# The low parts of nine experts' weights move from GpSimd to VectorE, spread over every sixth tile of a routed mixture-of-experts loop, and the first sorted rows are loaded ahead of the weights

## The chip, the cores and the metric

The kernel runs on one core of one Trainium2 chip. The metric is the device time of one execution in microseconds; the median of several runs is compared.

## The reference, cut to what matters

A block with an attention layer and a mixture-of-experts layer for 2048 tokens of width 256. Only the second is touched:

```python
logits = h @ router_w.T                       # 16 experts
probs = softmax(logits); top_vals, top_idx = top_k(probs, 4)
top_vals = top_vals / max(top_vals.sum(-1), 1e-9)
comb = zeros((N, 16)).at[arange(N)[:, None], top_idx].add(top_vals)
g = einsum('nh,ehi->eni', h, w_gate)          # 256 -> 176 for each expert
u = einsum('nh,ehi->eni', h, w_up)
y = einsum('eni,eih->enh', silu(g) * u, w_down)   # 176 -> 256
routed = einsum('enh,ne->nh', y, comb)
shared = silu(h @ sh_gate) * (h @ sh_up) @ sh_down
x = x + gb * (routed + sigmoid(h @ sh_gate_w) * shared)
```

All of it is float32.

## The kernel before, in words

Every large product is made of three products in a rounded format (fp32r): each operand is split into a high part (a rounding cast, on ScalarE) and a low part (the operand less its high part, on VectorE or GpSimd), and `product` adds low x high, high x high and high x low. So the weights of each of the 16 experts (128 x 1216 numbers, 608 KB) need a high and a low part in `w_ex` before the expert is used. `expert_high(e)` makes the high one and raises the semaphore `ex_high`; `expert_low(e)` makes the low one and raises `ex_low`.

The last stage handles the tokens sorted by expert. An earlier step scatters every chosen token's row into a DRAM table `xs`, in order of its expert and padded to tiles of 128 rows (`L1524`, on GpSimd, by indirect DMA). The loop then goes over 79 tiles (NTILE = 8192 / 128 + 15), and each tile belongs to one expert, whose number TensorE reads from a table (`expert(i)`, a register in `e_at[i]`). For tile i:

- SP loads its rows into a ring of 8 buffers, `xs_t` (`load_xs`, L1220); from tile 8 on it first waits until the add of tile i - 8 has landed.
- TensorE turns the rows (`turn_h`, L1348); ScalarE makes the high part `hs` (`h_high`, L1479), VectorE the low part (`h_low`, L1745) and, at once behind it, the row weights `w_col` with a small reduction of 128 x 16 numbers (L1749, output w_junk).
- `gate_up` on TensorE (six products, through L1178 to L1180), `silu_tile` on ScalarE (L1486), `act_mul` on VectorE (L1757), `turn_a` on TensorE (L1378), `a_high` on ScalarE (L1493), `a_low` on VectorE (L1762), `down_r` on TensorE (six products).
- `weigh_y` on VectorE (L1771) scales the result into `y_out`, and GpSimd adds it to the rows of one of three accumulators in DRAM by an indirect DMA (`add_rows`, L1536).

Each engine's order is written out by hand in its own block; only semaphores connect them. TensorE runs `turn_h(i + 2)`, `gate_up(i + 1)`, `turn_a(i)`, `down_r(i - 1)` in iteration i; VectorE runs `h_low(i + 2)`, `act_mul(i + 1)`, `a_low(i)`, `weigh_y(i - 1)`.

The first seven experts (0 to 6) are split during the shared expert's stage before the loop, the low parts on VectorE (L1705). Experts 7 to 15 (NPREX = 8 marks the border) are split inside the loop, one a tile, in its first tiles: the high part on ScalarE (L1464), the low part on GpSimd (L1529). Their raw weights lie in three buffers over the free `x_acc`, so the load of expert e waits for the low part of expert e - 3.

Of the kernel before, what the change touches and what calls it, by code (L numbers as in the profile page):

```python
# [32 lines left out]
E = 16  # L33
# [14 lines left out]
NPREX = 8  # L48
# [31 lines left out]
def build(nc, d):  # L80
    with ExitStack() as ctx:
# [1002 lines left out]
        with ExitStack() as ff:  # L1084
# [86 lines left out]
            xs_in = [sem(f"xs_in{b}", ff) for b in range(NXS)]  # L1171
            G_BANK, U_BANK, Y_BANK = 0, 2, 4
            NGT = NTG * NSH
            split_at = {6: 0, 9: 1, 12: 2, 15: 3, 18: 4, 20: 5, 22: 6}

            def product(out, lhs, rhs, start, stop):
# [23 lines left out]
            with nc.Block() as block:  # L1200
                @block.sync
                def _(sp):
# [5 lines left out]
                    def load_expert(e):  # L1208
                        s_in, n = stage_sem(e)
                        sp.dma_start(stage_of(e), d["w_ex"][e]).then_inc(s_in, 16)  # L1210
# [20 lines left out]
                    store_acc(3)  # L1231
                    sp.wait_ge(f["acc_set"], 16 * NTG)
                    sp.wait_ge(f["scattered"], 16 * NT * TOPK)
                    for t in range(3):
                        load_xs(t)
                        load_expert(NPREX - 1 + t)
                    for t in range(3, NTILE):
                        load_xs(t)
                        e = NPREX - 5 + t
                        if NPREX + 2 <= e < E:  # L1240
                            sp.wait_ge(f["ex_low"], e - 2)
                            load_expert(e)
                    out = d["out"].rearrange("(t p) n -> p t n", p=P)
                    for t in range(NTILE - NACC, NTILE):
                        wait_added(sp, t)
# [9 lines left out]
                def _(pe):  # L1255
# [102 lines left out]

                    def gate_up(i):

                        pe.wait_ge(f["ex_low"], min(i, E - 1) + 1)
                        pe.wait_ge(f["h_high"], i + 1)
                        if i >= 2:
                            pe.wait_ge(f["act_done"], i - 1)
                        out = psum[:, 2 + i % 2, 0:2 * I_MOE]
                        pe.wait_ge(f["h_split"], i + 1)
                        for k in range(KH):
                            ins = product(out, [hs[:, i % 2, part, k, :] for part in range(2)],
                                          [w_part(i, part, k * 2 * I_MOE, (k + 1) * 2 * I_MOE) for part in range(2)], k == 0, k == KH - 1)
                        ins.then_inc(f["gu_done"], 1)  # L1370
# [43 lines left out]
                def _(act):  # L1414
# [83 lines left out]
                    for i in range(NTILE):  # L1498
                        if i + 2 < NTILE:
                            h_high(i + 2)  # L1500
                        if i + 1 < NTILE:
                            silu_tile(i + 1)
                        a_high(i)
                        if NPREX - 1 <= i + 4 < E:
                            expert_high(i + 4)
                    for t in range(NTILE - NACC, NTILE):
                        wait_added(act, t)
                    for n in range(NTG):
# [2 lines left out]
                @block.gpsimd  # L1511
                def _(pool):
                    g = nc.gpsimd
                    g.iota(rows[:, :, ROW - 1].bitcast(U32), [[P, NT]], base=0, channel_multiplier=1).then_inc(f["id_in"], 1)
                    for half in range(2):
                        pool.wait_ge(f["var2"], half + 1)
                        rstd_half(half).then_inc(f["rstd2"], 1)
                    pool.wait_ge(f["id_in"], 1)
                    pool.wait_ge(filled, 16 * NFILL)
                    pool.wait_ge(f["idx_ready"], 1)  # L1520
                    for i in range(NT):
                        for j in range(TOPK):
                            c = i * TOPK + j
                            g.indirect_dma_start(xs[:], bass.IndirectOffsetOnAxis(ap=idx[:, c:c + 1], axis=0), rows[:, i, :], None).then_inc(f["scattered"], 16)  # L1524

                    def expert_low(e):

                        pool.wait_ge(f["ex_high"], e + 1)
                        g.tensor_tensor(w_ex[:, e, 1, :], stage_of(e), w_ex[:, e, 0, :].bitcast(F32), ALU.subtract).then_inc(f["ex_low"], 1)  # L1529

                    def add_rows(i):

                        pool.wait_ge(f["y_ready"], i + 1)
                        if i >= NACC:
                            wait_added(pool, i - NACC)
                        g.indirect_dma_start(acc[i % NACC][:], bass.IndirectOffsetOnAxis(ap=xs_t[:, i % NXS, ROW - 1:ROW].bitcast(U32), axis=0),  # L1536
                                             y_out[:, i % NY, :], None, compute_op=ALU.add).then_inc(f[f"added{i % NACC}"], 16)

                    pool.wait_ge(f["acc_set"], 16 * NTG)
                    for i in range(NTILE):  # L1540
                        if NPREX - 1 <= i + 5 < E:
                            expert_low(i + 5)
                        add_rows(i)
                    for t in range(NTILE - NACC, NTILE):
                        wait_added(pool, t)

                @block.vector
                def _(dve):
# [231 lines left out]
                    for i in range(NTILE):  # L1780
# [4 lines left out]
                        a_low(i)  # L1785
                        if i >= 1:
                            weigh_y(i - 1)
                    weigh_y(NTILE - 1)
                    for n in range(NTG):
                        dve.wait_ge(fin_in[n], 48)  # L1790
# [76 lines left out]
```

## Time and profile before

| | |
|---|---|
| median of 3 runs | 1328.72 us (1326.69 to 1332.74) |
| the profiled execution | 1330.82 us, span in the profile 1329.0 us |
| mean granted TensorE clock | 0.947 |
| TensorE busy in the span | 1183.8 us, 89% |
| VectorE busy | 991.7 us, 75% |
| ScalarE busy | 891.4 us, 67% |
| GpSimd busy | 561.4 us, 42% |

The span runs from the first to the last instruction; the execution's own time is 1.8 us longer. The shares are means over stages with different limits. The attention layer fills the time up to about 950 us, the router and the shared expert up to 1085, the loop over sorted tiles lies between 1085 and 1299 us, and the final sum and store end the span. Engine names in rows: PE is TensorE, DVE VectorE, ACT ScalarE, POOL GpSimd, SPq the SP engine's DMA issues. "[0.71 <-DVE y_out L1771]" behind a row is the engine's idle time just before it and what ended it.

### The profile page before, as it was taken

The page shows a single profiled execution, that of the slowest core. Times are in us where ns is not written, and L with a number is a line of the kernel's source. Part 1 is how long each engine was busy: PE and PEld are TensorE (multiplying, and loading weights), DVE is VectorE, ACT ScalarE, POOL GpSimd, SP SyncE. Part 2 cuts the span into 40 slices and gives each one's busy share as a digit, 9 for nine tenths or more (in the row PEclk, how much of TensorE's full clock was granted, in tenths as well). Part 3 has the DMA queues.
Part 4 walks back from the last instruction along what each step waited for, and adds up shares of the span by engine and source line. Part 5 has one row for each costly group of instructions (what it writes and reads, how often), then busy time and mean ns, then how long its engine had stood idle before and what let it go on. Part 6 is the DMA issues. An engine that isn't in the chain of part 4 may idle for free. (4 is left out here: it accounts for less than half of the span.)

```text
span 1329.0 us, 24420 instructions
## 1 busy us (share of the span) xinstructions
PE 1183.8 (89%) x7526; PEld 1025.5 (77%) x7526; DVE 991.7 (75%) x2455; ACT 891.4 (67%) x3196; POOL 561.4 (42%) x435
## 2 busy tenths in 40 slices
PE   4469999999999999999999999997679957899990
PEld 2248888888888888888888888886368856799890
DVE  5857888878888788887888778774985539866663
ACT  1338898989989889989898898884313324444440
POOL 4523433334333343333333333330117748866661
PEclk7788999999999999999999999998799978999995
DMA  7135111111111111111100000002005555677769
GB/s 234 32 126 167 38 29 36 29 36 35 32 36 29 35 34 33 36 30 34 38 6 3 1 1 1 1 1 78 2 10 193 172 183 144 114 120 120 116 104 268
DMA packets 79455, 90.97 MB, mean 68 GB/s; under 512 B 14177, under 2 KB 73826, under 8 KB 78946
## 3 DMA queue, kind: packets, MB, share of 16 engines
q1 hardware_dynamic: 61650, 66.64, 16.6%
q0 software_dynamic: 14448, 19.31, 8.7%
q10 hardware_dynamic: 3232, 3.46, 0.8%
q8 instruction: 65, 1.06, 0.3%
q14 instruction: 60, 0.49, 0.1%
HBM read 65.89 MB, written 40.66 MB: 80 GB/s over the span
## 5 line engine op out<-in xcount | busy, mean ns | idle before, releaser
L798 ACT ACTIVATE prob<-psum,nmx,rstd_q 128x256 f32<-128x256 f32 (+16 forms) x512 | 243.1, 521 | 0.0
L1055 POOL TENSOR_TENSOR prob<-prob,inv 128x512 f32<-128x512 f32 x64 | 83.1, 1299 | 293.9 <-DVE inv L921 293.9
L656 PE MATMUL psum<-w_split,h_now 128*128 128x512 f32 x384 | 158.8, 414 | 8.4 <-DVE h_now L976 7.9
L1059 POOL TENSOR_TENSOR rstd<-ms_eps,half_const 128x4 f32<-128x4 f32 x64 | 88.5, 1383 | 181.5 <-DVE ms_eps L887 181.5
L778 ACT ACTIVATE squares<-qk_tok 128x128 f32<-128x128 f32 x512 | 152.1, 304 | 3.5 <-DVE qk_tok L880 3.1
L657 PE MATMUL psum<-w_split,h_now 128*128 128x512 f32 x384 | 152.9, 398 | 0.0
L658 PE MATMUL psum<-w_split,h_now 128*128 128x512 f32 x384 | 152.8, 398 | 0.0
L1536 POOL DMA_INDIRECT acc<-y_out,xs_t x79 | 122.7, 1553 | 70.7 <-DVE y_out L1771 64.3
L711 PEld LDWEIGHTS psum<-probT,v_ring 128*128 128x128 f32 x1024 | 119.3, 192 | 13.0 <-ACT probT L820 12.9
L711 PE MATMUL psum<-probT,v_ring 128*128 128x128 f32 x1024 | 126.9, 277 | 0.0
L798 ACT ACTIVATION_READ_ACCUMULATOR prob<-psum,nmx,rstd_q 128x1 f32 x512 | 121.6, 238 | 0.0
L656 PE MATMUL psum<-keys,qT 128*128 128x266 f32 (+15 forms) x256 | 108.8, 425 | 0.0
L696 PE MATMUL psum<-ident,prob 128*128 128x128 f32 (+7 forms) x768 | 105.8, 275 | 2.5 <-DVE prob L924 2.5
L1524 POOL DMA_INDIRECT xs<-rows,idx x64 | 69.8, 1091 | 72.0 <-DVE idx L1676 52.8
L778 ACT ACTIVATION_READ_ACCUMULATOR squares<-qk_tok 128x1 f32 x512 | 98.9, 193 | 0.0
L696 PEld LDWEIGHTS psum<-ident,prob 128*128 128x128 f32 (+7 forms) x768 | 90.0, 136 | 5.5 <-DVE prob L924 2.7
L656 PEld LDWEIGHTS psum<-w_split,h_now 128*128 128x128 f32 x384 | 73.2, 191 | 21.6 <-issue 6.7
L1067 POOL TENSOR_TENSOR rstd<-ms_eps,half_const 128x4 f32<-128x4 f32 x64 | 66.5, 1039 | 51.1 <-DVE ms_eps L889 51.1
L658 PEld LDWEIGHTS psum<-w_split,h_now 128*128 128x128 f32 x384 | 72.9, 190 | 17.8
L820 ACT COPY probT<-psum 128x512 f32<-128x512 f32 x128 | 68.8, 589 | 26.2 <-PE psum L696 26.0
L880 DVE TENSOR_TENSOR qk_tok<-psum,bias_qk 128x1024 f32<-128x1024 f32 x64 | 77.9, 1217 | 5.8 <-DMA bias_qk<-in_bias_qk 5.2
L657 PEld LDWEIGHTS psum<-w_split,h_now 128*128 128x128 f32 x384 | 73.1, 190 | 11.7
(280 smaller groups left out, 3704.2 us busy)
## 6 DMA issues: line engine op xcount, KB each, us to landing
xs<-in_pads SPq DMA_DIRECT2D x45, 273.0 KB, 3.4
xs_t<-xs SPq DMA_DIRECT2D x79, 136.5 KB, 2.7
x_acc<-in_w_ex SPq DMA_DIRECT2D x9, 608.0 KB, 4.0
w_stage<-in_w_groups SPq DMA_DIRECT2D x48, 96.0 KB, 1.9
acc<-in_pads SPq DMA_DIRECT2D x2, 2176.0 KB, 14.8
stage<-in_w_ex SPq DMA_DIRECT2D x7, 608.0 KB, 4.7
sh_raw<-in_w_sh SPq DMA_DIRECT2D x1, 2304.0 KB, 8.6
x_acc<-in_x SPq DMA_DIRECT2D x2, 1024.0 KB, 14.4
```

What stands on the lines that cost most here:

```text
L656: t.matmul(out, lhs[1], rhs[0], start=start, stop=False)
L657: t.matmul(out, lhs[0], rhs[0], start=False, stop=False)
L658: last[0] = t.matmul(out, lhs[0], rhs[1], start=False, stop=stop)
L696: ins = t.transpose(psum[0:n, t_banks[c], h * P:(h + 1) * P], prob[:, h, lo:lo + n], ident[:])
L711: t.matmul(psum[:, V_BANK, h * P:(h + 1) * P], v_ring[:, c, h * HD:(h + 1) * HD], probT[:, c, h, :], start=False, stop=True, skip_group_ch ...
L778: ins = a.activation(squares[:, h, :], qk_tok[:, m, h, :], ACT.Square, accum_out=ms[:, m, h:h + 1])
L798: ins = a.activation(prob[:, h, lo:hi], psum[:, SC_BANK + h, lo:hi], ACT.Exp, bias=nmx[:, c, h:h + 1], scale=rstd_q[:, h:h + 1], accum_out ...
L880: v.tensor_tensor(qk_tok[:].rearrange("p m h d -> p (m h d)"), psum[:, 0:2, :].rearrange("p a b -> p (a b)"), bias_qk[:, group_of(u), :], ...
L1055: g.tensor_tensor(prob[:, heads, at], prob[:, heads, at], bc(inv[:, 0, heads], 2, 2 * P), ALU.mult).then_inc(s["prob_ready"], 1)
L1059: g.tensor_tensor(rstd[:, 0, :], ms_eps[:, 0, :], half_const[:, 0:HG], ALU.pow).then_inc(s["rstd_ready"], 1)
L1524: g.indirect_dma_start(xs[:], bass.IndirectOffsetOnAxis(ap=idx[:, c:c + 1], axis=0), rows[:, i, :], None).then_inc(f["scattered"], 16)
L1536: g.indirect_dma_start(acc[i % NACC][:], bass.IndirectOffsetOnAxis(ap=xs_t[:, i % NXS, ROW - 1:ROW].bitcast(U32), axis=0), y_out[:, i % NY ...
```

## The change

The low parts of experts 7 to 15 are made by VectorE instead of GpSimd, and no longer one a tile: expert 7 + k gets its high part in iteration 6k + 3 (ScalarE) and its low part in iteration 6k + 4 (VectorE, behind `weigh_y`). SP loads the rows of the first eight tiles, then experts 7 to 9, and then one expert behind the rows of tiles 12, 18, 24, 30, 36 and 42. `gate_up` waits for as many low parts as its own tile's expert needs, where it waited for one more in each of the first 16 tiles.

```diff
+            late_at = {6 * k + 3: NPREX - 1 + k for k in range(E - NPREX + 1)}
+            late_load = {6 * k + NXS + 4: NPREX + 2 + k for k in range(E - NPREX - 2)}
...
-                    for t in range(3):
+                    for t in range(NXS):
                         load_xs(t)
-                        load_expert(NPREX - 1 + t)
-                    for t in range(3, NTILE):
+                    for e in range(NPREX - 1, NPREX + 2):
+                        load_expert(e)
+                    for t in range(NXS, NTILE):
                         load_xs(t)
-                        e = NPREX - 5 + t
-                        if NPREX + 2 <= e < E:
-                            sp.wait_ge(f["ex_low"], e - 2)
-                            load_expert(e)
+                        if t in late_load:
+                            sp.wait_ge(f["ex_low"], late_load[t] - 2)
+                            load_expert(late_load[t])
...
-                        pe.wait_ge(f["ex_low"], min(i, E - 1) + 1)
+                        pe.wait_ge(f["ex_low"], i + 1 if i < NPREX - 1 else e_at[i] + 1)
...
                         a_high(i)
-                        if NPREX - 1 <= i + 4 < E:
-                            expert_high(i + 4)
+                        if i in late_at:
+                            expert_high(late_at[i])
...
-                    def expert_low(e):
-
-                        pool.wait_ge(f["ex_high"], e + 1)
-                        g.tensor_tensor(w_ex[:, e, 1, :], stage_of(e), w_ex[:, e, 0, :].bitcast(F32), ALU.subtract).then_inc(f["ex_low"], 1)
-
...
                     for i in range(NTILE):
-                        if NPREX - 1 <= i + 5 < E:
-                            expert_low(i + 5)
                         add_rows(i)
...
                         if i >= 1:
                             weigh_y(i - 1)
+                        if i - 1 in late_at:
+                            expert_low(late_at[i - 1])
```

VectorE, iterations 3 and 4 of the loop, before. The names are the tiles written and read; L1757 is `act_mul`, L1762 `a_low`, L1771 `weigh_y`, L1745 `h_low`, L1749 the row weights.

```order
L1771 SCALAR_TENSOR_TENSOR y_out<-psum,w_col,gates 128x256
L1745 TENSOR_TENSOR hs<-psum,hs 128x256
L1749 ISA w_junk,w_col<-xs_t,owner 128x16
L1749 ISA w_col 128x1
L1757 TENSOR_TENSOR act_r<-silu_r,psum 128x176
L1762 TENSOR_TENSOR acs<-psum,acs 128x256
L1771 SCALAR_TENSOR_TENSOR y_out<-psum,w_col,gates 128x256
L1745 TENSOR_TENSOR hs<-psum,hs 128x256
L1749 ISA w_junk,w_col<-xs_t,owner 128x16
```

VectorE at the same place in the changed kernel, where all lines stand 5 lower.

```order
L1766 SCALAR_TENSOR_TENSOR y_out<-psum,w_col,gates 128x256
L1740 TENSOR_TENSOR hs<-psum,hs 128x256
L1744 ISA w_junk,w_col<-xs_t,owner 128x16
L1744 ISA w_col 128x1
L1752 TENSOR_TENSOR act_r<-silu_r,psum 128x176
L1757 TENSOR_TENSOR acs<-psum,acs 128x256
L1766 SCALAR_TENSOR_TENSOR y_out<-psum,w_col,gates 128x256
L1700 TENSOR_TENSOR w_ex<-x_acc,w_ex 128x1216
L1740 TENSOR_TENSOR hs<-psum,hs 128x256
L1744 ISA w_junk,w_col<-xs_t,owner 128x16
L1744 ISA w_col 128x1
```

The split of an expert's low part (L1700, 128x1216) now stands behind `weigh_y` and in front of the next `h_low`; there are nine such rows, in every sixth iteration. On GpSimd nine rows of the same form (L1529) are gone from between its adds.

SP's DMA issues at the start of the loop, before: L1220 loads a tile's rows, L1210 an expert's weights.

```order
L1220 DMA xs_t<-xs 128x273
L1210 DMA x_acc<-in_w_ex 128x1216
L1220 DMA xs_t<-xs 128x273
L1210 DMA x_acc<-in_w_ex 128x1216
L1220 DMA xs_t<-xs 128x273
L1210 DMA x_acc<-in_w_ex 128x1216
L1220 DMA xs_t<-xs 128x273 x5
L1210 DMA x_acc<-in_w_ex 128x1216
L1220 DMA xs_t<-xs 128x273
```

The same place in the changed kernel (L1222 and L1212).

```order
L1222 DMA xs_t<-xs 128x273 x8
L1212 DMA x_acc<-in_w_ex 128x1216 x3
L1222 DMA xs_t<-xs 128x273 x5
L1212 DMA x_acc<-in_w_ex 128x1216
L1222 DMA xs_t<-xs 128x273 x6
L1212 DMA x_acc<-in_w_ex 128x1216
L1222 DMA xs_t<-xs 128x273 x6
L1212 DMA x_acc<-in_w_ex 128x1216
L1222 DMA xs_t<-xs 128x273 x6
```

The rows of eight tiles now come first, three experts follow, and the other six experts stand apart by six loads of rows; before, they followed the rows of single tiles.

TensorE between the turning of a tile's rows and its `gate_up`, before: L1353 reads the number of an expert, L1178 to L1180 are the products.

```order
L1348 MATMUL psum<-ident,xs_t_13792 128x128
L1353 TENSOR_LOAD e_tab_13802
L1353 ISA x2
L1178 ISA [waits f_act_done,f_h_split,f_h_high,f_ex_low]
L1178 MATMUL psum<-w_ex_13786,hs_13798 128x352
L1179 MATMUL psum<-w_ex_13786,hs_13798 128x352
L1180 ISA
```

The same place in the changed kernel.

```order
L1350 MATMUL psum<-ident,xs_t_13792 128x128
L1355 TENSOR_LOAD e_tab_13802
L1355 ISA x2
L1363 REGISTER_ALU
L1180 ISA [waits f_act_done,f_h_split,f_h_high,f_ex_low]
L1180 MATMUL psum<-w_ex_13786,hs_13798 128x352
L1181 MATMUL psum<-w_ex_13786,hs_13798 128x352
L1182 ISA
```

One REGISTER_ALU row is added, for the owner plus one; it stands there for each of the tiles 7 to 78.

## Rows read from the trace of the kernel before

**Rows 1.** Windows of L1771 (y_out) alone: stretch, its length, busy us (count), clock, DMA.
```profile
1098.00:1157.50 59.50, 8.00 (x17) 0.91 0.60 135
1157.50:1219.90 62.40, 12.83 (x27) 1.00 0.72 119
```

**Rows 2.** Timeline, L1771 on VectorE: start, length, instruction.
```profile
1098.48 0.47 DVE L1771 SCALAR_TENSOR_TENSOR y_out<-psum,w_col,gates 128x256 f32<-128x256 f32 x1
...
1157.57 0.48 DVE L1771 SCALAR_TENSOR_TENSOR y_out<-psum,w_col,gates 128x256 f32<-128x256 f32 x1
...
1219.98 0.48 DVE L1771 SCALAR_TENSOR_TENSOR y_out<-psum,w_col,gates 128x256 f32<-128x256 f32 x1
```

**Rows 3.** Windows, all engines: busy us (count), clock, DMA share, GB/s.
```profile
1098.00:1143.50 45.50, 33.44 (x189) 27.98 (x188) 43.38 (x68) 21.45 (x45) 41.24 (x20) 0.89 0.57 140
...
1157.50:1219.90 62.40, 61.76 (x435) 57.26 (x432) 43.34 (x163) 26.05 (x81) 41.99 (x28) 1.00 0.72 119
```

**Rows 4.** Timeline from 1107.9 us, GpSimd and VectorE.
```profile
1107.98 3.31 POOL L1529 TENSOR_TENSOR w_ex<-x_acc,w_ex 128x1216 fp32r<-128x1216 f32 x1
1108.07 3.26 DVE L1749 CUSTOM_DVE_ANT_0 w_junk<-xs_t,owner 128x16 f32<-128x16 f32 x1
```

**Rows 5.** Windows of L1749 (w_junk) alone.
```profile
1103.00:1143.20 40.20, 28.50 (x18) 0.87 0.61 155
...
1165.00:1290.00 125.00, 9.42 (x108) 1.00 0.72 118
```

**Rows 6.** Tile w_ex: count, then ns min/median/max, first and last start, form.
```profile
L1464 ACT CAST w_ex<-x_acc x9: 1208/1209/1213, 1102.7 to 1136.4; 128x1216 fp32r<-128x1216 f32 x9
...
L1705 DVE TENSOR_TENSOR w_ex<-stage,w_ex x7: 1424/1425/1426, 1004.9 to 1073.4; 128x1216 fp32r<-128x1216 f32 x7
```

**Rows 7.** Timeline of a late tile.
```profile
1158.16 0.42 DVE L1745 TENSOR_TENSOR hs<-psum,hs 128x256 fp32r<-128x256 f32 x1
...
1158.33 1.55 POOL L1536 DMA_INDIRECT acc<-y_out,xs_t  x1 [0.71 <-DVE y_out L1771]
...
1159.99 0.42 PE L1178 MATMUL psum<-w_ex,hs 128*128 x1
```

**Rows 8.** The chain that ended last, in order of time: start, us, what.
```profile
1157.72 0.39 PE psum L1178
1158.11 0.16 PE psum L1179
```

**Rows 9.** Timeline of the loop's start, SP, TensorE and VectorE.
```profile
1084.86 0.33 SPq L1220 DMA_DIRECT2D xs_t<-xs  x1
...
1085.71 0.43 SPq L1220 DMA_DIRECT2D xs_t<-xs  x1
...
1086.90 0.69 PE L1348 MATMUL psum<-ident,xs_t 128*128 128x128 f32 x2 [8.30 <-DMA xs_t<-xs]
...
1088.10 0.42 DVE L1745 TENSOR_TENSOR hs<-psum,hs 128x256 fp32r<-128x256 f32 x1 [4.66 <-ACT hs L1479]
...
1090.73 0.69 PE L1348 MATMUL psum<-ident,xs_t 128*128 128x128 f32 x2 [3.15 <-DMA xs_t<-xs]
...
1091.07 0.64 PE L1178 MATMUL psum<-w_ex,hs 128*128 x1
```

**Rows 10.** DMA, 1165 to 1215 us: packets, MB, share; then issues with us to landing.
```profile
q0 software_dynamic: 3168, 2.88, 52.0%
q1 hardware_dynamic: 3046, 2.96, 20.0%
...
xs_t<-xs SPq DMA_DIRECT2D x21, 136.5 KB, 2.6
acc<-y_out,xs_t POOLq DMA_INDIRECT x22, 3.9
```

**Rows 11.** DMA, 1106 to 1130 us.
```profile
q1 hardware_dynamic: 1440, 3.81, 49.9%
```

**Rows 12.** Line L1524, the scatter of rows: count, ns min/median/max, first and last start.
```profile
L1524 POOL DMA_INDIRECT xs<-rows,idx x64: 956/963/1965, 992.0 to 1079.7; - x64
```


## The prediction

> **What bounds the kernel now.** I first divided the span by stage with the windows view. The attention part (60 to 950 us) is untouched by the diff, and so are the router and the shared expert. The change lives in the last stage, the 79 sorted tiles of the routed experts. I took the start of each tile's weighting (`weigh_y`, y_out) as the tile's clock mark. Before 1157.5 us 17 tiles start theirs, and in the next 62.4 us 27 do [rows 1]. Tile 0 is at 1098.48, tile 17 at 1157.57, tile 44 at 1219.98 [rows 2]. So a tile takes (1219.98 - 1157.57) / 27 = 2.31 us late in the loop, but (1157.57 - 1098.48) / 17 = 3.48 us early in it.
>
> The engine windows tell who sets each rate [rows 3]. From 1157.5 us on TensorE is busy 61.76 of 62.40 us, and VectorE only 43.34: TensorE is the bound, and VectorE idles 19.06 / 27 = 0.71 us a tile. From 1098 to 1143.5 us it is the other way round: VectorE 43.38 and GpSimd 41.24 of 45.50 us, TensorE 33.44, its granted clock down to 0.89 on average.
>
> What VectorE does there is mostly not work. Its little `w_junk` reduction (128x16) starts at 1108.07, just after GpSimd began an expert's low part at 1107.98, and ends with it: 3.26 us against 3.31 us [rows 4]. The same instruction with its accumulator read is 28.50 us for 18 rows while GpSimd splits, and 9.42 us for 108 rows later [rows 5]: 3.17 us against 0.17 us for a tile. Nine experts, nine such stalls: 28.50 - 9 x 0.17 = 26.9 us of VectorE held up by GpSimd's reads. [...]
>
> **The change, part by part.**
>
> *Low parts off GpSimd.* The nine GpSimd splits (3.31 us that one) disappear, and with them what holds VectorE up. If nothing new stalls, tiles 0 to 17 go at the late rate: 17 x 2.31 = 39.3 us instead of 59.09 us. Gain 19.8 us. As a check from the other side: 26.9 us of stall less the 0.71 us that VectorE has free in each of nine tiles (6.4 us) is 20.5 us.
>
> *Low parts on VectorE.* The seven earlier experts are split there already, by the same 128x1216 form: 1425 ns each [rows 6]. Nine more are 12.8 us of VectorE work, one in every sixth tile (iterations 4, 10, ... 52). In six tiles VectorE has 6 x 0.71 = 4.3 us free, so it has room. The question is whether one lump of 1.42 us reaches TensorE. In a late tile `h_low` starts at 1158.16, and the `gate_up` that needs it starts at 1159.99 [rows 7]. With the split in front, VectorE is free about 0.4 us after weighting began at 1157.57, so the split would run (an estimate) 1157.97 to 1159.39, `h_low` to 1159.8: 0.2 us before TensorE wants it. Behind `h_low` are queued the next `act_mul`, `a_low` and `weigh_y`; they start some 0.65 us late, and TensorE asks for each of them only after another whole `gate_up`, about 0.9 us. I cost it at nothing. If TensorE's cover of 0.2 us is gone, each 0.1 us beyond costs 0.9 us in all; at the worst all nine land on the path, 9 x 1.42 = 12.8 us.
>
> *High parts on ScalarE,* 1.21 us each [rows 6], move from nine consecutive tiles to every sixth. ScalarE uses 26.05 of 62.40 us [rows 3], 1.35 us free a tile. It runs one iteration ahead of VectorE's low part, so the two delays do not add up. Nothing.
>
> *The wait of `gate_up`.* It was for a constant, min(i, 15) + 1, and is now for the owner of the tile plus one. Counted from the reference's selections, the experts take 3, 4, 6, 4, 4, 12, 4, 2, 5, 5, 5, 3, 4, 5, 4 and 2 tiles, so experts 7 to 15 are first wanted at tiles 37, 39, 44, 49, 54, 57, 61, 66 and 70, and are ready in iterations 4 to 52. The wait is never really waited for. But the listing shows one REGISTER_ALU more in front of each of 72 `gate_up`s, and this is just where TensorE's queue is thin: in the chain the first product behind a pair of turned tiles takes 0.39 us where the next takes 0.16 [rows 8], so some 0.1 to 0.2 us of instruction handling (a TENSOR_LOAD and three ISA rows) is exposed there in every tile, and TensorE is the bound. Nothing shows one REGISTER_ALU alone. From below it is free; from the nearest row, 0.23 us over four rows, it is 0.06 us, 4.1 us for 72. I take 0.05 us: a loss of 3.6 us.
>
> *Order of the first loads.* Today tile 1's rows are issued behind expert 7's 608 KB; issued at 1085.71, they let the second turn start only at 1090.73, though the first tile's rows, issued at 1084.86, let the first turn start at 1086.90, 2.0 us later [rows 9]. With rows first, tile 1's are issued near 1085.3 and land near 1087.5. Then `gate_up(0)` waits for `h_low(0)`, which starts at 1088.10 and takes 0.42. So `gate_up(0)` starts at about 1088.6 instead of 1091.07: gain 2.4 us. Experts 7 to 9 come 3 us later than now but are wanted 15 us on. Below, this gain is nothing if eight loads hold each other up.
>
> *Later expert loads,* six of them, now stand between loads of rows in SP's queue at every sixth tile instead of every tile. SP no longer waits there: each load comes 2 tiles or more after the low part that frees its buffer (12 against 4, 18 against 10, ...). Rows come through a ring of 8: a tile's weighting, 0.76 us to the add (1157.57 to 1158.33, [rows 2, 7]), 3.9 us to its landing, 2.6 us for the new rows [rows 10]: 7.3 us, and they are wanted 4 tiles on, 9.2 less 0.2 us. Slack 1.7 us. In the dense stretch the SP queue's transfers took 49.9% of 24 us; less six row loads at 20.0% x 50 / 21 = 0.48 us each, an expert is 1.5 us of all 16 engines [rows 10, 11]. The adds are 52.0% x 50 / 22 = 1.18 us each. Six tiles with one expert keep the queues busy 6 x 1.66 + 1.5 = 11.5 of 13.9 us. A delay of 1.5 us is inside the slack: nothing; if both the add and the rows are held up by all of it, 3.0 - 1.7 = 1.3 us x 6 = 8 us lost.
>
> **Sum.** 19.8 + 2.4 - 3.6 = 18.6 us. The profiled execution took 1330.8 us (span 1329.0 and 1.8 us around it), so it would become 1312.2; from the median of the runs, 1328.7, it is 1310.1. I say 1310.
>
> **The rivals.** A measurement of this kernel tells a difference of about 0.5% (6.6 us) from none.
> - *The lump on VectorE reaches TensorE.* For it: the cover is 0.2 us only. Against it: VectorE has 4.3 us in six tiles. Half of each lump on the path: 6.4 us, 1316.5. Whole: 1323. Chance 0.10, one third of it for the whole lump.
> - *The ring of rows runs dry behind expert loads.* For it: 83% busy queues. Against: 1.7 us of slack, and a delay of 1.5 us that would have to strike twice. 1310 + 8 = 1318. Chance 0.07.
> - *VectorE's split holds up GpSimd's adds.* GpSimd's scatter instructions, which ran beside the seven earlier splits, take 963 ns mostly and 1965 at most [rows 12], so 1.0 us of hold-up happens. GpSimd has (62.40 - 41.99) / 27 = 0.76 us free a tile [rows 3]; with the 0.65 us that weighting is late already, 1.65 us is just inside the 1.7 us of slack. If all 1.42 us is held up, 2.07 - 1.7 = 0.4 us x 9, 3.6 us: 1314. Chance 0.07. [...]
> - *The stalls are not GpSimd's.* Then only the load order gains: 1326. The two matched ends speak against it. Chance 0.03.
> - *The other side: slower.* The register's wait costs TensorE in each of 72 tiles. From 22.2 / 72 = 0.31 us a tile on, it eats all that is won, at 0.40 us it gives 1335. All handling exposed there today is 0.23 us for four rows, so one more would have to cost more than the four. Chance 0.04.
> - My forecast keeps 0.69.
>
> **How the numbers follow.** Faster by over 0.5% means under 1322: the forecast, two thirds of the first rival, the second and the third, 0.69 + 0.07 + 0.07 + 0.07 = 0.90, a little less for the unknown price of the wait: 0.89. Within 0.5%: 0.07. Slower: 0.04. Range: below, the register costs nothing and the steady rate holds, 19.8 + 2.4 = 22.2 us, 1306.5, and 2 us for the runs' own spread: 1304. Above, up to a costly lump or a dry ring together with the dearer register: 1319.
>
> **What the profile after would show.** `w_junk` at 0.17 us in every tile; nine 1.42 us splits on VectorE; GpSimd with adds alone; tile 0's weighting 2.4 us earlier, tile 17's 22 us earlier; 2.31 to 2.38 us a tile from tile 2 to the last; granted clock 1.00 through the loop. I am wrong if TensorE waits for hs or act_r behind each split, if it waits for rows behind each expert load, or if the first `gate_up` product grows beyond 0.45 us.

## The result, and the profile after

The changed kernel takes 1319.5 us (median of 6 runs, 1316.6 to 1322.1) against 1331.2 us for the kernel before in the same runs: a ratio of 0.992, 95% interval 0.9904 to 0.9937. It is faster by 0.8%, some 10.6 us, where 18.6 us were forecast (1310 us). The profiled execution has a span of 1317.3 us.

The engine windows of the changed kernel, over the stretches of [rows 3] (busy us and count of TensorE, its weight loads, VectorE, ScalarE, GpSimd; then clock, DMA share, GB/s):

```profile
1098.00:1143.50 45.50, 43.58 (x298) 39.19 (x297) 32.07 (x112) 20.83 (x59) 31.96 (x19) 1.00 0.71 132
1157.50:1219.90 62.40, 59.15 (x403) 53.05 (x402) 44.55 (x154) 28.20 (x80) 42.85 (x26) 1.00 0.74 141
```

Early in the loop TensorE is now busy 43.58 of 45.50 us (33.44 before) at a granted clock of 1.00. But late in the loop it does less than before in the same time: 59.15 us and 403 products where it was 61.76 us and 435. The windows of `y_out` alone, beside [rows 1]:

```profile
1098.00:1157.50 59.50, 11.38 (x24) 1.00 0.73 138
1157.50:1219.90 62.40, 11.85 (x25) 1.00 0.74 141
```

24 tiles pass before 1157.5 us where 17 did, but in the next 62.4 us only 25 where 27 did. The first line holds the gain that was forecast (tiles 0 to 17 take 42.3 us, where 59.1 was before and 39.3 forecast), the second the loss, which was forecast far smaller. The tile view (count, ns min/median/max, first and last start) gives the length of the loop:

```profile
L1766 DVE SCALAR_TENSOR_TENSOR y_out<-psum,w_col,gates x79: 471/474/484, 1096.9 to 1285.1; 128x256 f32<-128x256 f32 x79
L1533 POOL DMA_INDIRECT acc<-y_out,xs_t x79: 1553/1557/2492, 1098.1 to 1287.3; - x79
```

From the first weighting to the last it is 1285.1 - 1096.9 = 188.2 us; before, 1296.7 - 1098.5 = 198.3 us [rows 2 has the first]. And GpSimd's add, which was 1548 to 1611 ns, now takes up to 2492.

The forecast mechanism itself is there. The small reduction that stood for 3.3 us [rows 4] is never over 0.21 us in 79 tiles, and the nine late splits are on VectorE at 1414 ns:

```profile
L1744 DVE CUSTOM_DVE_ANT_0 w_junk<-xs_t,owner x79: 161/165/208, 1089.7 to 1279.3; 128x16 f32<-128x16 f32 x79
```

```profile
L1700 DVE TENSOR_TENSOR w_ex<-x_acc,w_ex x9: 1411/1414/1418, 1104.6 to 1223.6; 128x1216 fp32r<-128x1216 f32 x9
```

The loop's start, beside [rows 9]:

```profile
1086.05 3.65 SPq L1222 DMA_DIRECT2D xs_t<-xs  x8
...
1088.18 1.34 PE L1350 MATMUL psum<-ident,xs_t 128*128 128x128 f32 x4 [8.36 <-DMA xs_t<-xs]
...
1089.38 0.42 DVE L1740 TENSOR_TENSOR hs<-psum,hs 128x256 fp32r<-128x256 f32 x1 [5.63 <-ACT hs L1481]
...
1090.06 0.65 PE L1180 MATMUL psum<-w_ex,hs 128*128 x1 [0.54 <-ACT hs L1481]
```

Both turns of rows come at once (four transposes from 1088.18), and the first `gate_up` product starts 4.01 us after SP's first load of rows (1086.05 to 1090.06), where it was 6.21 us (1084.86 to 1091.07).

Two starts of the weighting show how long a quiet tile is, one with no split and no expert's load near:

```profile
1173.48 0.47 DVE L1766 SCALAR_TENSOR_TENSOR y_out<-psum,w_col,gates 128x256 f32<-128x256 f32 x1
...
1175.82 0.47 DVE L1766 SCALAR_TENSOR_TENSOR y_out<-psum,w_col,gates 128x256 f32<-128x256 f32 x1
```

2.34 us; before, quiet tiles were 2.22 to 2.26 us (2.31 was the mean with the disturbed ones). The difference stands in front of the first product of `gate_up`. The chain there:

```profile
1203.51 0.12 issue
1203.63 0.43 PE psum L1180
```

0.12 us of waiting for nothing that the profile shows, then 0.43 us to the next product; before it was 0.39 us in all in the tile of [rows 8], and 0.27 to 0.43 us in others of that chain. Single tiles vary, so the medians say more: from the start of the two turns to the first product of `gate_up`, over the 73 tiles from 1100 us on for which the timeline has both, it is 0.28 us before and 0.39 us in the change.

### The profile page after: what moved, and what is told of

It reads as the page before. It is cut to its first block and busy times, and to the rows that moved or that the text cites. A ratio compares the mean times of both kernels' runs of the same rounds, so it can differ in the third digit from the quotient of the medians.

```text
span 1317.3 us, 24492 instructions
## 1 busy us (share of the span) xinstructions
PE 1183.1 (90%) x7526; PEld 1023.4 (78%) x7526; DVE 976.4 (74%) x2464; ACT 889.4 (68%) x3196; POOL 544.4 (41%) x426
## 3 DMA queue, kind: packets, MB, share of 16 engines
q8 instruction: 65, 1.06, 0.3%
## 5 line engine op out<-in xcount | busy, mean ns | idle before, releaser
L1533 POOL DMA_INDIRECT acc<-y_out,xs_t x79 | 131.4, 1663 | 77.8 <-DVE y_out L1766 76.5
L711 PEld LDWEIGHTS psum<-probT,v_ring 128*128 128x128 f32 x1024 | 119.5, 192 | 13.0 <-ACT probT L820 12.8
```

Source lines behind the costliest of these rows:

```text
L711: t.matmul(psum[:, V_BANK, h * P:(h + 1) * P], v_ring[:, c, h * HD:(h + 1) * HD], probT[:, c, h, :], start=False, stop=True, skip_group_ch ...
```

## The experiments

All times are medians of chip runs against the kernel before on the same chip; "quiet tile" is read from starts of `y_out` as above, "loop" is from the first to the last of them. The loop is that of one execution, which is not always near the median: the profiled one took 7.9 us more than the median in e5_const_wait_late, 4.1 in e4_read_owner_later, 2.5 in e12_before_ring9, and 2.3 to 2.8 less in e6_gpsimd_spread, e10_const_ring9 and e11_ring9_noalu_halves.

| run | ratio to before (95%) | loop in its profile, us |
|---|---|---|
| the change | 0.9920 (0.9904 to 0.9937) | 188.2 |
| e1_const_wait | 0.9994 (0.9981 to 1.0008) | 197.8 |
| e2_before_reg | 1.0061 (1.0043 to 1.0079) | 204.3 |
| e3_reg_without_alu | 0.9904 (0.9889 to 0.9919) | 186.7 |
| e4_read_owner_later | 0.9962 (0.9948 to 0.9975) | 195.4 |
| e5_const_wait_late | 0.9893 (0.9872 to 0.9915) | 194.6 |
| e6_gpsimd_spread | 1.0011 (0.9995 to 1.0026) | 199.7 |
| e7_vector_dense | 0.9939 (0.9920 to 0.9959) | 187.8 |
| e8_rows_first | 0.9973 (0.9960 to 0.9987) | 197.2 |
| e9_ring9 | 0.9899 (0.9883 to 0.9914) | 185.4 |
| e10_const_ring9 | 0.9837 (0.9824 to 0.9851) | 178.1 |
| e11_ring9_noalu_halves | 0.9824 (0.9811 to 0.9837) | 176.0 |
| e12_before_ring9 | 0.9984 (0.9973 to 0.9994) | 195.7 |

**The wait of gate_up: four runs.**

```diff
-  pe.wait_ge(f["ex_low"], i + 1 if i < NPREX - 1 else e_at[i] + 1)
+  pe.wait_ge(f["ex_low"], i + 1 if i < NPREX - 1 else min(E, NPREX - 1 + max(0, (i - 2 - 4) // 6 + 1)))
```

> The change with gate_up waiting for a constant again, the number of low parts that are made by then in any case (valid because this input's experts 7 to 15 all come later). Nothing else differs. Theory R (the wait's extra instruction at TensorE's thin place costs 0.1 us in each of 72 tiles, 7 us): the loop from the first to the last weighting shrinks from 188.3 to about 181 us, a late tile takes 2.31 us again, the time is 18 to 20 us below before. Rival L (the nine lumps on VectorE cost the missing 8 us, 0.9 us each): no difference to the change beyond 1 us, late tiles stay at 2.40 us.

It came out as neither forecast has it, with all of the gain lost: 1328.0 against 1329.1 us. My constant was badly chosen. It asks for each late low part in the very tile in which it can first be had, and TensorE stood for VectorE's split. The waits view:

```profile
PE psum L1180 <- DVE w_ex L1700: 12.9, 8, 1.8
```

12.9 us in eight waits, up to 1.8 us each. So its time tells nothing on the register, but it tells what a wait costs that demands a thing as soon as it is scheduled rather than when it is needed. Its quiet tiles, 2.22 to 2.26 us, are still a hint. The other way round, the register put into the kernel before:

```diff
-  pe.wait_ge(f["ex_low"], min(i, E - 1) + 1)
+  pe.wait_ge(f["ex_low"], i + 1 if i < NPREX - 1 else e_at[i] + 1)
```

> The kernel before with nothing but the wait of gate_up taken from the register (owner plus one) from tile 7 on. GpSimd still splits. Theory R: tiles after the splits take 2.41 instead of 2.31 us, and the time rises by about 6 to 7 us (in the nine tiles that GpSimd holds up the cost is hidden). Rival L: no difference to before.

+0.61%, 8.1 us (5.7 to 10.5), and 6.0 us in the loops of the two profiles: theory R. The rival, that only VectorE's lumps cost, can't explain a loss in a kernel that has none. Which part of it, the addition or the register in the comparison:

```diff
-  pe.wait_ge(f["ex_low"], i + 1 if i < NPREX - 1 else e_at[i] + 1)
+  pe.wait_ge(f["ex_low"], max(i, 1) if i < NPREX - 1 else e_at[i])
...
-  v.tensor_tensor(w_ex[:, e, 1, :], ...).then_inc(f["ex_low"], 1)
+  ins = v.tensor_tensor(w_ex[:, e, 1, :], ...)
+  if e > 0:
+      ins.then_inc(f["ex_low"], 1)
```

(All other waits on ex_low count one lower too; the owners of tiles 7 on are 2 or more here, so the register is never zero.)

> The change, with the low parts counted one lower (expert 0's low part raises no semaphore), so that the register is compared as it is, and the REGISTER_ALU row is gone while the wait against a register stays. If the extra instruction is the cost, the time falls to that of the constant wait (18 to 20 us below before); if the register comparison in the wait is the cost, it stays at the change's 10.6 us below before.

Its quiet tiles take 2.22 to 2.26 us, as before the change: the REGISTER_ALU is the 0.1 us, and comparing with a register costs nothing that shows in them. But the whole time fell only by 2 us against the change (0.9904, the intervals overlap), where 18 to 20 us below before were forecast if the instruction is the cost: tiles of 2.9 to 3.9 us appeared. The ring below takes that up. The last of the four tried to hide the handling:

```diff
                         if i + 2 < NTILE:
                             turn_h(i + 2)
-                            expert(i + 2)
                         if i + 1 < NTILE:
                             gate_up(i + 1)
+                        if i + 2 < NTILE:
+                            expert(i + 2)
```

> The change, with the reading of the next owner (TENSOR_LOAD and two ISA rows) moved from between turn_h and gate_up to behind gate_up, where TensorE's products of 0.16 us each cover it. If what is exposed before gate_up is instruction handling in general (theory R's reason), each tile gains 0.1 to 0.2 us: a late tile 2.2 to 2.3 us instead of 2.40, 8 to 15 us faster than the change. If the gap there is the latency of the products' data instead, nothing changes.

A miss, in the wrong direction: 5 to 6 us slower than the change, most tiles of 2.4 to 2.8 us. TensorE's timeline:

```profile
1240.11 0.38 PE L1350 MATMUL psum<-ident,xs_t 128*128 128x128 f32 x2
...
1240.27 0.42 PE L1180 MATMUL psum<-w_ex,hs 128*128 x1
...
1241.18 0.32 PE L1182 MATMUL psum<-w_ex,hs 128*128 x1
...
1241.77 0.41 PE L1380 MATMUL psum<-ident,act_r 128*128 128x128 f32 x2 [0.27 <-issue]
```

From the start of the turns of rows to `gate_up` it is only 0.16 us (1240.11 to 1240.27), better than the change's; but behind the last product of `gate_up` (1241.18) `turn_a` starts only at 1241.77, where the next row used to follow after 0.16 us. So it costs some 0.43 us there; in the median of 72 tiles from 1100 us on `turn_a` follows after 0.40 us, where it is 0.16 in the change. In the change, where reading and addition stand behind the turns, the gap is 0.42 us:

```profile
1242.27 0.38 PE L1350 MATMUL psum<-ident,xs_t 128*128 128x128 f32 x2
...
1242.69 0.42 PE L1180 MATMUL psum<-w_ex,hs 128*128 x1
```

That is 0.26 us more than the 0.16 here. So these products did not cover the instruction handling behind them, and "thin place" was the wrong picture: by the medians the reading adds 0.24 us behind them and 0.23 behind the transposes, and it is not known from these runs why the place behind the transposes gives the faster kernel. The medians of this gap over the loop price the rows there: 0.16 us with the addition but without the reading (this run), 0.28 with the reading but without the addition (before), 0.39 with both (the change). Beside the other, the reading's three rows are 0.23 us and the one of the addition 0.11.

**A constant that asks late enough.**

```diff
+  pe.wait_ge(f["ex_low"], i + 1 if i < NPREX - 1 else min(E, NPREX - 1 + max(0, (i - 12) // 6)))
```

> The change with a constant in gate_up's wait, but one that asks for the low part of expert 7 + k only from tile 6k + 18 on (right for this input alone), twelve tiles later than in e1_const_wait, so that TensorE never stands for a split just being made. Theory R: a quiet tile takes 2.24 us instead of the change's 2.34, and the time is 5 to 7 us below the change's, 16 to 18 us below before (not the full 7 where the ring of rows now gets short sooner). Rival L (lumps cost it): as the change, 10.6 us below before.

0.9893: 14.2 us below before, between the two forecasts of this run (16 to 18, and 10.6). Again the quiet tiles are 2.22 to 2.26 us and again there are long ones. Its profiled execution is the slowest of the six (1323.6 us), so its tiles show the kind of loss and not its usual size. In the waits view from 1100 us on, GpSimd's waits for earlier adds are 9.0 us (1.1 in the change), and TensorE's for rows 5.5 us (none in the change, but for 0.3 us of a weight load):

```profile
POOL acc L1533 <- DMA acc<-y_out,xs_t: 9.0, 13, 1.4
...
PE psum L1350 <- DMA xs_t<-xs: 5.5, 7, 2.8
```

And the first long tile (3.99 us, 1116.84 to 1120.83), all engines:

```profile
1114.51 0.48 DVE L1766 SCALAR_TENSOR_TENSOR y_out<-psum,w_col,gates 128x256 f32<-128x256 f32 x1
...
1116.84 0.48 DVE L1766 SCALAR_TENSOR_TENSOR y_out<-psum,w_col,gates 128x256 f32<-128x256 f32 x1
1117.23 1.42 DVE L1700 TENSOR_TENSOR w_ex<-x_acc,w_ex 128x1216 fp32r<-128x1216 f32 x1
...
1117.46 0.44 PE L1350 MATMUL psum<-ident,xs_t 128*128 128x128 f32 x2 [0.70 <-DMA xs_t<-xs]
1117.80 2.27 POOL L1533 DMA_INDIRECT acc<-y_out,xs_t  x1 [0.98 <-DVE y_out L1766]
...
1120.83 0.48 DVE L1766 SCALAR_TENSOR_TENSOR y_out<-psum,w_col,gates 128x256 f32<-128x256 f32 x1
```

The turn at 1117.46 waited 0.70 us for the rows of tile 13, which SP issues behind expert 10's 608 KB and which took 5.5 us to land. Then VectorE's split (1117.23) and GpSimd's add (1117.80) meet, and the add takes 2.27 us. One tile in this profile even took 7.1 us: TensorE waited 2.8 us for rows, and GpSimd had begun an add 2.1 us late, for nothing that the profile shows. What was behind that one stays open.

**Spreading or moving.**

```diff
-                        if i - 1 in late_at:          # VectorE
-                            expert_low(late_at[i - 1])
...
                         add_rows(i)                   # GpSimd
+                        if i in late_at:
+                            expert_low(late_at[i])
```

(on e5_const_wait_late)

> As e5_const_wait_late, but the nine late low parts are back on GpSimd, in every sixth tile. It parts the two halves of the change, spreading and moving. [...] If what costs is that nine splits stand in a row, spreading alone wins it back: each stall is spent in six tiles' 4.3 us of free time, and the time is within 4 us of e5_const_wait_late.

1.0011: the whole gain is gone: on GpSimd the nine splits cost as much spread out as in a row. One split (start, length):

```profile
1117.06 0.48 DVE L1773 SCALAR_TENSOR_TENSOR y_out<-psum,w_col,gates 128x256 f32<-128x256 f32 x1
...
1118.65 3.59 DVE L1751 CUSTOM_DVE_ANT_0 w_junk<-xs_t,owner 128x16 f32<-128x16 f32 x1
...
1118.82 3.37 POOL L1540 TENSOR_TENSOR w_ex<-x_acc,w_ex 128x1216 fp32r<-128x1216 f32 x1
...
1122.75 0.47 DVE L1773 SCALAR_TENSOR_TENSOR y_out<-psum,w_col,gates 128x256 f32<-128x256 f32 x1
...
1124.22 0.47 DVE L1773 SCALAR_TENSOR_TENSOR y_out<-psum,w_col,gates 128x256 f32<-128x256 f32 x1
```

VectorE's reduction is caught for 3.59 us, the weighting comes 5.69 us after the last one, and one short tile (1.47 us) follows. Two tiles of 7.16 us instead of 4.5: 2.7 us lost of 3.4, though VectorE has 4.3 us of free time in six tiles. Five of the nine splits cost that much or more. In the other four the reduction is caught for only 1.5 to 2.0 us, since the split had begun 1.4 to 2.0 us before it, and the tiles there lose 0.3 to 0.8 us. Free time spread over tiles does not take up one stop of 3.6 us; a stop of 2.0 us it nearly does.

```diff
                     for i in range(NTILE):            # GpSimd, kernel before
-                        if NPREX - 1 <= i + 5 < E:
-                            expert_low(i + 5)
                         add_rows(i)
...
                             weigh_y(i - 1)            # VectorE
+                        if NPREX - 1 <= i + 4 < E:
+                            expert_low(i + 4)
```

> The kernel before with only the engine of the late low parts changed: VectorE makes them, one a tile as before, with the constant wait and the load order of before. VectorE needs about 1.6 + 1.42 = 3.0 us in each of nine tiles instead of 4.5 us: 9 x 1.5 = 13.5 us below before. If it comes out at or under the change, the spreading bought less than its register wait cost.

0.9939: 8.1 us below before, 5 less than forecast. Tiles with a split are 3.14 us, near the forecast 3.0, but three take 3.6 to 4.4 us. The first of them, SP and TensorE:

```profile
1106.32 0.33 SPq L1210 DMA_DIRECT2D x_acc<-in_w_ex  x1
...
1106.70 0.44 SPq L1220 DMA_DIRECT2D xs_t<-xs  x1
...
1111.03 0.44 PE L1348 MATMUL psum<-ident,xs_t 128*128 128x128 f32 x2 [2.01 <-DMA xs_t<-xs]
```

These rows, issued right behind an expert's 608 KB, took 4.3 us to land, where 2.6 is the median of [rows 10]. Moving alone is worth 8 us, spreading alone (with the new load order and the constant wait) nothing; the whole change, which has both, the new load order and the register's price, 10.6, and 14.2 with the constant wait.

**The order of the first loads.**

```diff
-                    for t in range(3):
+                    for t in range(NXS):
                         load_xs(t)
-                        load_expert(NPREX - 1 + t)
+                    for e in range(NPREX - 1, NPREX + 3):
...
```

(kernel before; expert 10 waits for its buffer as it did)

> The kernel before with only the order of the first loads changed: eight tiles' rows, then experts 7 to 10, the rest as before. The first weighting comes 2.4 to 2.8 us earlier after SP's first load, and if nothing gives it back the time is 2.5 us below before. If the nine splits in a row set the time from tile 2 on whatever the start (they wait for expert 10's load, which now comes later), it is unchanged.

0.9973, 3.6 us (1.7 to 5.3): the forecast 2.4 us is inside. From SP's first load of rows to the first weighting it is 10.8 us (1082.67 to 1093.5) against 13.6 us [rows 2, 9]:

```profile
1082.67 3.65 SPq L1220 DMA_DIRECT2D xs_t<-xs  x8
```

```profile
L1775 DVE SCALAR_TENSOR_TENSOR y_out<-psum,w_col,gates x79: 466/475/484, 1093.5 to 1290.7; 128x256 f32<-128x256 f32 x79
```

**The ring of rows.**

```diff
-NXS = 8
+NXS = 9
```

> The change with a ring of nine row buffers instead of eight (2.4 us more slack). Theory Q: what is lost beyond the register's 0.10 us a tile is the ring of rows running dry where an expert's load stands before the rows and VectorE's split has held up GpSimd's add by 0.7 to 0.9 us. Then the tiles of 2.8 to 3.3 us outside the split tiles themselves disappear, TensorE's waits for rows in the loop go to near zero, and the time is 2 to 4 us below the change. Rival L: the losses are the split tiles' own 2.73 us; a deeper ring changes nothing.

> e5_const_wait_late with nine row buffers. Theory Q: there the faster TensorE (2.24 us a quiet tile) left the ring less slack and it stood dry at nearly every expert's load (tiles of 3.0 to 4.1 us). With nine buffers these go, and the whole price of the register shows: 7 us below e9_ring9, 20 to 22 us below before. Rival L: 13 to 15 us below before, as e5_const_wait_late.

> The kernel before with nine row buffers. There the ring runs dry only now and then (single tiles of 3.0 to 3.2 us, three in the loop): 0 to 3 us below before. If it gains as much as e9_ring9 does over the change, the ring is no matter of the change.

The three answer together, and each came out within its forecast. On the kernel before, 2 us (0.9984). On the change, 0.9899 against 0.9920, 2.8 us, and the loop 2.8 us shorter; the intervals of the two ratios overlap, but tiles over 2.7 us outside the split tiles, five in the change (3.29, 2.87, 2.85, 2.81 and 2.71), are gone. The longest of the five, in the change, shows how; first in the chain that ended last:

```profile
1104.93 4.82 DMA acc<-y_out,xs_t
1109.76 3.83 DMA xs_t<-xs
```

and in the timeline:

```profile
1113.64 0.44 PE L1350 MATMUL psum<-ident,xs_t 128*128 128x128 f32 x2
...
1114.70 0.42 PE L1180 MATMUL psum<-w_ex,hs 128*128 x1 [0.62 <-ACT hs L1481]
```

The add of tile 3, held up by the first split, lands 4.82 us after its issue; only then are the rows of tile 11 issued, while expert 10's load is close behind, and they land 3.83 us later, at 1113.59. The turn starts at once, 0.25 us later than it would have. But `gate_up` follows 1.06 us behind it instead of 0.39. Such gaps of over 0.65 us stand in nine of 73 tiles of the change, some 4 us over the usual gap in all, and in none with nine buffers; in the same stretch of that kernel's chain (1100 to 1130 us) there is no DMA. So a turn 0.25 us late was followed by `gate_up` 0.67 us later than usual. In e4_read_owner_later, where the reading stands elsewhere, a turn 0.6 us late (1146.04) is followed by it after 0.40 us, 0.24 more than usual there. The profile names ScalarE's `hs` for the 0.62 us, and whether the place of the reading makes the difference is not shown: no run tests it alone.

With the constant wait the ring was worth 7.4 us (0.9893 to 0.9837, intervals apart), and there the register's whole price comes out: e9 to e10 8.2 us by the ratios, 7.3 us by the loops. Two starts of a quiet tile in e10_const_ring9:

```profile
1216.78 0.48 DVE L1766 SCALAR_TENSOR_TENSOR y_out<-psum,w_col,gates 128x256 f32<-128x256 f32 x1
...
1219.00 0.47 DVE L1766 SCALAR_TENSOR_TENSOR y_out<-psum,w_col,gates 128x256 f32<-128x256 f32 x1
```

2.22 us. And the lump itself, in halves (on e3_reg_without_alu with nine buffers):

```diff
+  at = slice(part * EX_COLS // 2, (part + 1) * EX_COLS // 2)
+  ins = v.tensor_tensor(w_ex[:, e, 1, at], stage_of(e)[:, at], w_ex[:, e, 0, at].bitcast(F32), ALU.subtract)
+  if part == 1:
+      ins.then_inc(f["ex_low"], 1)
...
-                        if i - 1 in late_at:
-                            expert_low(late_at[i - 1])
+                        for part in range(2):
+                            if i - 1 - part in late_at:
+                                expert_low_part(late_at[i - 1 - part], part)
```

> Nine row buffers, the register compared as it is (no REGISTER_ALU), and each late low part made in two halves of 608 columns in two following iterations. If the lump of 1.42 us itself costs (a split tile takes 2.73 us, the next mostly 1.9), halves give two tiles of 2.3 us, and GpSimd's adds are held up by half as much. Expected 20 to 23 us below before, and within 2 us of e10_const_ring9.

0.9824, 23.4 us below before, the lowest time of all, though its interval overlaps that of e10_const_ring9. Its y_out row beside that of e10_const_ring9:

```profile
L1776 DVE SCALAR_TENSOR_TENSOR y_out<-psum,w_col,gates x79: 473/474/484, 1094.4 to 1270.3; 128x256 f32<-128x256 f32 x79
```

```profile
L1766 DVE SCALAR_TENSOR_TENSOR y_out<-psum,w_col,gates x79: 471/474/484, 1093.2 to 1271.2; 128x256 f32<-128x256 f32 x79
```

176.0 against 178.1 us for the loop; no tile in it is over 2.6 us (the first) and none at a split over 2.4.

## Why the prediction was wrong

Two terms failed: the register's row, put at 0.05 us where 0.10 to 0.11 was measured, and the ring of rows, put at nothing.

*The stall removed.* Right, in place, cause and size. The reduction never waits, the clock is 1.00, and e10 and e11 reach 178 and 176 us of loop, 20.2 and 22.3 less than before, some 2 us of it the ninth buffer's (e12); 19.8 was forecast for it. Tiles 0 to 17 take 39.1 us in e11, where 39.3 was forecast. e6 shows the cause: with the splits back on GpSimd, even spread out, the gain is gone.

*Order of first loads.* 2.4 us forecast; 2.2 us to the first product in the profile, 3.6 us (1.7 to 5.3) in e8.

*The register (the term "a loss of 3.6 us").* Mis-sized. I took 0.05 us for the REGISTER_ALU from 0.23 us over four rows. It is 0.10 us: e2 0.61% or 8.1 us (6.0 by the loops), e9 against e10 8.2 us by the times and 7.3 by the loops, 72 x 0.10 = 7.2. Dividing what is exposed by all four rows gave too little: the change against e4 has 0.23 us for three of them, 0.08 each. And the 0.39 us of [rows 8] was one tile, not every tile's. With nine buffers this is 3.7 to 4.6 us of the miss of 8. The prediction's own sign of it came: it called itself wrong if the first `gate_up` product grew beyond 0.45 us, and the chain has 0.12 + 0.43.

*The lump on VectorE, "I cost it at nothing".* Nearly. The split of the change at 1134.50:

```profile
1134.11 0.47 DVE L1766 SCALAR_TENSOR_TENSOR y_out<-psum,w_col,gates 128x256 f32<-128x256 f32 x1
...
1134.50 1.42 DVE L1700 TENSOR_TENSOR w_ex<-x_acc,w_ex 128x1216 fp32r<-128x1216 f32 x1
...
1134.86 2.48 POOL L1533 DMA_INDIRECT acc<-y_out,xs_t  x1 [0.85 <-DVE y_out L1766]
...
1135.84 0.41 DVE L1740 TENSOR_TENSOR hs<-psum,hs 128x256 fp32r<-128x256 f32 x1
...
1136.20 0.38 PE L1350 MATMUL psum<-ident,xs_t 128*128 128x128 f32 x2
...
1136.85 0.47 DVE L1766 SCALAR_TENSOR_TENSOR y_out<-psum,w_col,gates 128x256 f32<-128x256 f32 x1
...
1136.97 0.42 PE L1180 MATMUL psum<-w_ex,hs 128*128 x1 [0.39 <-DVE act_r L1752]
```

The weighting comes 2.74 us after the last one, but TensorE's turn at 1136.20 is not late (the one before it started at 1133.87, 2.33 us earlier). The `gate_up` behind it starts after idling 0.39 us. That looks as if the cover of 0.2 us was not enough, and it is not so: the same place with nine buffers, e9_ring9, has no such gap.

```profile
1134.61 0.42 DVE L1740 TENSOR_TENSOR hs<-psum,hs 128x256 fp32r<-128x256 f32 x1
...
1134.99 0.38 PE L1350 MATMUL psum<-ident,xs_t 128*128 128x128 f32 x2
...
1135.35 0.42 PE L1180 MATMUL psum<-w_ex,hs 128*128 x1
```

In both kernels `h_low` ends 0.04 to 0.05 us after the turn starts, and with nine buffers `gate_up` follows 0.36 us behind the turn's start, where it was 0.77. So the lump alone does not make these 0.39 us; they go with the ninth buffer, as the ring's other gaps do. In e9 a split tile and the next make 4.65 to 4.87 us, two quiet tiles; only the tile behind them is long, 2.47 to 2.65 us, for a cause that stays open. Halves win 2.1 us of loop for all nine (e11 against e10, one profile each, the intervals of their times overlap; they also differ in the register's form, shown free by e3's quiet tiles).

*The ring, "inside the slack: nothing".* This step failed. I reckoned a slack of 1.7 us from landings of 3.9 and 2.6 us, medians of a stretch without expert loads, and looked at the two delays apart: an expert's load (1.5 us), the add held up by VectorE's split (1.0 us). They can come together: for tile 11 the landings were 4.82 and 3.83 us, 2.15 more than the 6.5 reckoned. The add took 2.48 us at 1134.86 where 1.55 is normal, so the third rival's mechanism was real too, and alike behind each of the nine splits (2.48 or 2.49 us); behind the halves of e11 it is mostly 1.85. It is held to the split's end: at each of the nine splits the add ends 1.41 to 1.44 us after the split does, and so it is in e10, where some adds start later and take only 2.08 to 2.2 us. Nine buffers win 2.8 us in the change and 7.4 in the kernel with the faster TensorE. The two errors hid each other: the register's 0.10 us a tile gave the ring 0.4 us more slack (an estimate, 4 tiles), which would be why taking the register away alone (e3, e5) gave 2 and 3.6 us and not 8.

The sum as it came out, against 18.6 us forecast: the register 4 us dearer, the ring 2.8 and the lumps 2 leave 9.8; 10.6 were measured, with an interval of 8.4 to 12.8. How the miss divides depends on the order: with the register taken out first, it is worth only 2 to 3.6 us (3.6 were forecast), and the ring behind it 7.4.

VectorE and GpSimd hold each other up in both directions here. In e6 VectorE's reduction beside GpSimd's split (3.36 to 3.40 us) ends 0.03 to 0.05 us after the split does at all nine of them, whether its row starts 0.11 to 0.60 us before the split's (five, 3.53 to 4.00 us long) or 1.43 to 1.97 us behind it (four, 1.46 to 2.02 us); undisturbed it takes 0.17 us. And in the change GpSimd's add that starts 0.35 or 0.36 us behind the start of VectorE's split takes 2.48 us instead of 1.55, 0.93 us more. What the two instructions share is not shown: the prediction put the stall down to GpSimd's reads, and no run has a split that reads from elsewhere.

## What to carry to other kernels

Before a constant becomes a value that is computed on the bounding engine's queue, price the added row at the full 0.1 us measured here times its count, and look for a form without it, such as counting the semaphore from another base. (The constants of e5 and e10 are right for this input alone; e3's form needs owners above 0 from tile 7 on.) When an engine's stall is removed, work out the slack of the loop's ring of buffers with all delays of one place added up, and with the landings near a large load and not those of a calm stretch; one more buffer was worth 2 to 7 us here and cost no time. And free time of an engine, spread in pieces of 0.7 us, took 1.4 us lumps nearly for nothing, but not stops of 3.6 us.

## What the runs showed of the hardware that was not expected

- One REGISTER_ALU row in front of a product went with 0.10 us more a tile: quiet tiles take 2.22 to 2.26 us in the kernel before and in e10_const_ring9 without it, and 2.31 to 2.36 us in the change, e2_before_reg and e9_ring9 with it; in the time it was 8.1 us for 72 tiles (e2 against before). A semaphore compared with a register instead of a constant cost nothing that shows in quiet tiles (e3_reg_without_alu, 2.22 to 2.26 us).
- The reading of a register from a table (TENSOR_LOAD and two ISA rows) between the turn and the first product of `gate_up` went with 0.39 us between their starts in the change, against 0.16 us without it in e4_read_owner_later: 0.23 us. Behind the last product of `gate_up`, where e4 has it, the next row starts after 0.40 us in the median, against 0.16 us in the change, and after 0.59 us in the tile at 1241.77: 0.24 and 0.43 us.
- In the change, a turn whose rows landed 0.25 us late (at 1113.59) was followed by the next product after 1.06 us instead of the median 0.39.
- GpSimd's indirect DMA instruction (the add, 1.55 us) took 2.48 or 2.49 us beside each of the nine 128x1216 splits on VectorE in the change, and ended 1.41 to 1.44 us after the split did; beside the halves of 0.78 us in e11_ring9_noalu_halves it mostly took 1.85 us.
- VectorE's 128x16 reduction, 0.17 us in quiet tiles, took 3.59 us beside GpSimd's 3.37 us split in e6_gpsimd_spread, and its row ended 0.05 us after the split's.
